# The mixer's arc tangent moved ahead of the sines on ScalarE, and its angle product moved up on GpSimd

**Trace summary.** The page is one execution under the profiler, slowest core; times in us unless marked ns, Lnnn a source line. Parts: engine busy times, 40 slices in busy tenths (PEclk is TensorE's granted clock), DMA queues, the critical chain, the costliest instruction groups (busy, mean ns, idle before and its releaser), DMA issues.

```text
span 761.5 us, 13660 instructions
## 1 busy us (share of the span) xinstructions
PE 639.1 (84%) x3768; PEld 470.9 (62%) x3768; DVE 552.3 (73%) x1706; ACT 373.1 (49%) x705; POOL 520.7 (68%) x656
## 2 busy tenths in 40 slices
PE   3379879999952678889999999898988989999991
PEld 2245558888841246556666757575755658898961
DVE  4665756565628989897989899989874556666638
ACT  1122215545423889686776766654212215454535
POOL 3787784666664876897879768876785735666650
PEclk9998989999985779999999999899999999999997
DMA  9511223333216000000000000000000133333228
GB/s 266 172 44 50 81 68 75 86 92 86 79 33 217 0 1 1 0 2 1 1 1 1 2 8 12 18 8 22 23 32 30 53 98 81 85 90 91 73 65 287
DMA packets 49368, 46.34 MB, mean 61 GB/s; under 512 B 8456, under 2 KB 42861, under 8 KB 49296
## 3 DMA queue, kind: packets, MB, share of 16 engines
q1 hardware_dynamic: 40592, 28.54, 13.7%
q0 software_dynamic: 8704, 16.93, 6.8%
HBM read 25.30 MB, written 21.19 MB: 61 GB/s over the span
## 4 chain that ended last, share of the span: by engine, by line
PE 37%; POOL 28%; issue 14%; DVE 12%; ACT 5%; DMA 2%; SPq 0%; POOLq 0%; DVEq 0%; ACTq 0%
POOL xs L717 12%; POOL ys L733 8%; PE ps_tr L1709 4%; PE ps_tr L2111 3%; PE ps_go L1709 2%; PE ps_go L2098 2%; POOL arena L551 1%; PE ps_tr L1897 1%; PE ps_go L2111 1%; PE ps_go L1880 1%; PE ps_go L1884 1%; PE ps_a L2085 1%; PE ps_a L2087 1%; PE ps_a L2086 1%; PE ps_b L2085 1%
## 5 line engine op out<-in xcount | busy, mean ns | idle before, releaser
L733 POOL DMA_INDIRECT ys<-arena,dest x144 | 140.8, 978 | 89.3 <-issue 64.7
L717 POOL DMA_INDIRECT xs<-rows,pos x128 | 127.7, 997 | 53.4 <-issue 35.8
L2111 PE MATMUL ps_tr<-w_down_e,arena 128*128 x384 | 50.7, 275 | 0.0
L1556 DVE TENSOR_TENSOR hid<-silu_a,ps_b 128x512 f32<-128x512 f32 x36 | 24.8, 688 | 34.6 <-ACT silu_a L1048 34.6
L1556 DVE TENSOR_TENSOR hid<-silu_a,ps_a 128x512 f32<-128x512 f32 x36 | 24.8, 688 | 34.6 <-ACT silu_a L1048 34.6
L1028 ACT ACTIVATE silu_a<-ps_a 128x512 f32<-128x512 f32 x32 | 19.1, 597 | 57.7 <-PE ps_a L2049 56.6
L2111 PEld LDWEIGHTS ps_tr<-w_down_e,arena 128*128 128x128 f32 x384 | 46.7, 192 | 0.0
L1523 DVE TENSOR_TENSOR hid<-silu_a,ps_b 128x512 f32<-128x512 f32 x32 | 21.9, 687 | 32.8 <-PE ps_b L2051 31.0
L1057 ACT ACTIVATE arena<-ps_go 128x512 f32<-128x512 f32 x72 | 42.6, 592 | 2.0 <-PE ps_go L2098 2.0
L2098 PE MATMUL ps_go<-ident,hid 128*128 128x128 f32 x288 | 43.2, 273 | 0.2
L2098 PEld LDWEIGHTS ps_go<-ident,hid 128*128 128x128 f32 x288 | 35.6, 140 | 10.0 <-DVE hid L1556 0.5
(11 more groups left out here) (362 smaller groups left out, 1978.2 us busy)
## 6 DMA issues: line engine op xcount, KB each, us to landing
arena<-xs SPq DMA_DIRECT2D x144, 65.0 KB, 1.9
rows<-ys SPq DMA_DIRECT2D x8, 512.0 KB, 3.7
arena<-ys SPq DMA_DIRECT2D x8, 512.0 KB, 7.4
ys<-arena,dest POOLq DMA_INDIRECT x144
x<-in_L_attn_x SPq DMA_DIRECT2D x8, 256.0 KB, 4.6
arena<-in_L_ffn_ew SPq DMA_DIRECT2D x4, 512.0 KB, 6.9
xs<-rows,pos POOLq DMA_INDIRECT x128
out<-x SPq DMA_DIRECT2D x8, 256.0 KB, 3.5
```

The source lines that it names most:

```text
L717: pool.indirect_dma_start(xs, bass.IndirectOffsetOnAxis(pos[:, n, i:i + 1], 0), rows[:, n * TT + i % TT, :], None).then_inc(scattered, 16)
L733: pool.indirect_dma_start(ys, bass.IndirectOffsetOnAxis(dest[:, i:i + 1], 0), y_out[:, p % YRING, j, :], None, bounds_check=2 * TOK - 1, o ...
L1556: dve.tensor_tensor(hid[:, p % 2, 0, :].rearrange("p (j h) -> p j h", j=2), silu_a[:, p % 2, :].rearrange("p (j h) -> p j h", j=2), ps_pai ...
L2111: r = pe.matmul(ps_answers(p)[:, j * P:(j + 1) * P], hid_t[:, p % 2, at:at + P], w_down_e[:, bass.ds(which[2 * p + j], 1), k, :].rearrange ...
```

**Timings so far.**

| | before |
|---|---|
| median of 3 runs | 763.34 us (762.33 to 764.08) |
| profiled execution, its own time | 763.2 us |
| its span | 761.5 us |
| busy: TensorE / VectorE / GpSimd / ScalarE | 639.1 / 552.3 / 520.7 / 373.1 us |
| mixer, 320 to 440 us, busy of 120 us: TensorE / VectorE / GpSimd / ScalarE | 113.4 / 108.2 / 97.8 / 88.8 us |
| one steady iteration (the third gate's silu starts at 384.34 and 420.56) | 36.2 us |
| VectorE's idle time in that iteration (0.65 before the scan of the turns, 1.08 before the third hidden product, 0.61 before the last state update) | 2.3 us |

**Reference program.**

```python
h = x + _mixer(_rmsnorm(x, norm1_w), ...)

def _mixer(x, ...):
    z, xBC, dt_raw = jnp.split(x @ in_proj_w.T, ...)
    u, Bm, Cm = split(silu(causal_conv4(xBC)))
    Bm = Bm / (norm(Bm) + EPS); Cm = Cm / (norm(Cm) + EPS)
    dt = jax.nn.softplus(dt_raw + dt_bias)
    A = jnp.exp(A_log)
    def step(carry, inp):
        w, ys = carry
        S = 1.0 / (1.0 + dt_t ** 2 * A)
        w = S * (w - dt_t * A * ys + dt_t * B_t * u_t)
        ys = ys + dt_t * w
        o = einsum('bhdn,bn->bhd', ys, C_t)
        return (w, ys), o
    ...
```

**Change tried.** Two steps move. On ScalarE `arctan` goes from behind the copies of an iteration to just behind `inverse_exp` and `h_start`, ahead of the load of the silu and sine tables; `h_start` goes ahead of that load too. On GpSimd `angle_in` goes from behind the routing steps to second place, just behind `bc_conv`. No instruction is added or taken away by hand.

```diff
@@ GpSimd @@
             def body(at):
                 do(bc_conv, at(-3))
+                do(angle_in, at(-3))
                 do(gated_output, at(-5), 1)
                 do(norms, at(-1))
                 do(route_scatter, early(at(-9)), 0)
                 do(route_rstd, at(-7))
                 do(route_scatter, early(at(-9)), 1)
-                do(angle_in, at(-3))
                 do(log_refs, at(-3))
@@ ScalarE @@
                 do(root, at(-5))
                 do(inverse_ln, at(-5))
                 do(inverse_exp, at(-5))
+                do(h_start, at(-7))
+                do(arctan, at(-5))
                 silu_sin_set(at)
                 do(sine_c, at(-6))
-                do(h_start, at(-7))
                 do(sine_b, at(-6))
                 do(silu_gate, at(-8), 0)
...
                 do(tm_copy, at(-6), 0)
                 do(silu_z, at(-5), 1)
                 do(tm_copy, at(-6), 1)
-                do(arctan, at(-5))
                 exp_ln_set(at)
                 do(zt_copy, at(-4))
                 do(decays, at(-5))
```

**Estimate beforehand.** The prediction took a loop through VectorE, GpSimd and ScalarE to set the mixer's period. It summed 763.3 + 12 (first four or so steady blocks) + 4 (last three) - 1 (first block) = 778 us, range 766 to 788.

**Outcome.** The edit cost 2.5% of the run time.

The changed kernel takes 781.4 us (median of 8 runs, 779.6 to 783.7) against 762.3 us for the kernel before in the same sessions (median of 8, 761.1 to 764.1): ratio 1.0248, 95% interval 1.0231 to 1.0266, 19 us slower.

A forecast was written before the change was run, and what follows sets the result against it.

The forecast's parts named there:

- such a loop: Mixer block, kernel before: a loop through VectorE, GpSimd and ScalarE sets the period of 36.2 us.
- the sine's delay less VectorE's idle time: Steady block: VectorE waits 5.2 us for the sine, absorbs 2.3 us idle, and the rest returns in every block.
- The term of a steady block: First four or so steady mixer blocks: 2.9 us lost in each, 12 us together.
- the arc tangent's table load: ScalarE, between GpSimd's product (ends 411.5) and the sine (415.9): 1.28 us counted on the path.
- The first block: First mixer block, before the loop closes: may win 1 us.
- The last three blocks: Last three steady blocks, with VectorE routing work between normalization and C features: about half the loss, 4 us.
- the first five blocks: First block may win 1 us; the first four or so steady blocks lose 12 us.
- the product's 1.27 us: GpSimd's angle product behind the convolution (done 410.19): takes 1.27 us, ends at 411.5, ahead of arc tangent and sine.
- the gain: TensorE's wait before the step width's projection: of 2.5 us taken from ScalarE's stretch, at most 1.16 us comes back.

**Why the prediction was right, and where its steps missed.**

The forecast was 778 us, slower, within 766 to 788; measured were 781.4 us. The main cause is the one that it named.

**The cause.** VectorE makes the features of C (the C features) from a sine that ScalarE works out. In the changed kernel ScalarE works on block n's sine only after the arc tangent of block n+1, which needs GpSimd's angle product, which stands behind GpSimd's convolution, which stands behind the spread of B and C, which needs VectorE's normalization; and VectorE waits for the sine before it can go on to the next normalization. That closes a loop. From the normalization to the C features the way grew from 9.5 to 13.9 us in a steady block, VectorE waited 4.5 us there, gave back the 2.3 us that it had stood idle elsewhere, and the block went from 36.2 to 38.4 us. Two runs show that it is this loop. With the sines alone put back ahead of the arc tangent, and one table load more, the kernel took 766.8 us: 14.6 of the 19 us came back, and no wait for the sine was left. With ScalarE's order as changed, but GpSimd's convolution cut by 5 us, the steady block was back at 36.1 us, the waits for the sine fell from 20.1 to 2.4 us, and the change cost 8.2 us instead of 19. One statement of the prediction needs a correction: it said that such a loop set the period already in the kernel before. There VectorE did not wait for the sine in a steady block (it ended at 410.09, the C features started at 410.70); the loop came to bind only with the change.

**Slack first, then price.** The prediction took the sine's delay less VectorE's idle time. This held in the steady block: with GpSimd's product moved up, the arc tangent left late and the sine made to wait for the product, VectorE waited 1.9 us a block, and the block took 36.5 us instead of 36.2. Over the whole kernel 12.8 us of such waits went with 765.7 us against 764.9 without them, but that is a net of 2.9 us lost in the first two blocks and a gain in the next ones, where TensorE waited less and ran less at its lower clock.

**The term of a steady block was too large: 2.9 us forecast, 2.2 measured.** The forecast put the sine 5.2 us late. It counted the arc tangent's table load, 1.28 us, behind the product. The trace shows the load at 422.69, ahead of the wait that ends at 426.36, so it costs nothing on this path. Against it the product took 1.71 us instead of 1.27. VectorE's wait came out as 4.5 us. The Trainium skill, SBUF — State Buffer, section "Summary: rules for kernel authors", says that a VectorE operation with two SBUF inputs and a GpSimd operation that reads SBUF block one another, the second until the first is done. The trace agrees: the product, started at 424.61, runs beside a two-input operation of VectorE that started at 424.37, and it is 0.44 us longer than where it ran undisturbed; the VectorE operation had 0.59 us left.

**The first block was mis-signed and the next ones were too cheap.** The forecast said that the first block may win 1 us before the loop closes, and gave each steady one 2.9 us. The first lost 5.0 us, the second 5.0, the next two 3.1 and 3.7. The late sine is there from the first block (VectorE waits 5.8 us for it up to 282.03, before 0.9), and in that block VectorE's late read of a PSUM bank holds a projection of TensorE for 4.1 us. In the second and third blocks VectorE waited only 0.75 and 0.74 us for the sine. With the sines put back ahead of the arc tangent the step from the first block to the second was as long (35.3 us, changed kernel 34.7, before 29.6), so the second block's 5 us are not shown to be the late sine's. In that run the early arc tangent itself waited 2.7 us for GpSimd's product just before this step and held up ScalarE's work behind it, a wait that the prediction did not price. And TensorE runs longer at 1.2 GHz: the granted clock of 240 to 320 us is 0.75 against 0.82, of 320 to 400 us 0.94 against 1.00, and over the whole execution 16 us more are run at the lower clock; TensorE's busy time for the same matmuls grew by 8.3 us. One such stretch follows one in which TensorE stood partly idle: in 298 to 306 us of the changed kernel it was busy 4.6 of 8 us, and in 306 to 315 us the granted clock was 0.54. The Trainium skill, TensorE: Matmul & The Clock Gate, section "Terms", puts the penalty at the throttled time times (1 - K/N), half of it here, for the 16 us an estimate of 8 us; the measured 8.3 us of TensorE agree.

**The last three blocks were too dear: 4 us forecast, 0.35 measured.** There VectorE has routing work between the normalization and the C features, so that it reaches them later by itself. The gap to the kernel before was 18.98 us at the fifth block's C features and 19.33 us at the eighth's. The forecast had 11 us for the first five blocks, 8 too few, and 4 us for the last three, nearly 4 too many; the errors cancel in part, and that the total came nearer than its terms is luck.

**GpSimd's half was not free.** The forecast charged the product's 1.27 us to the sine alone. With only the product moved up, and ScalarE's order as before, the kernel took 764.9 us, 2.5 us more: the gated output comes behind the product, and in one early block TensorE waited 3.8 us for it instead of 0.4. In the changed kernel that wait does not appear, so these 2.5 us are not shown to be a part of the 19.

**Little of the gain came.** The forecast allowed at most TensorE's 1.16 us a block. In the run with the sines put back the wait before the step width's projection was gone and the steady block took 35.6 us, 0.6 us less; over the last four blocks together it was 1.2 us (151.5 us before, 150.3 us). More than that was lost in the first blocks.

**What stays open.** With the arc tangent early, the first blocks ran at a lower granted clock in all three kernels that had it (0.75 to 0.77 in 240 to 320 us, against 0.82 to 0.85 in the four with it late), also where the sine was not late. TensorE's busy time for the same matmuls was 4.2 us longer than before with the sines put back, where 4.5 us stayed lost, and 6.0 us longer by the change with the short convolution, where 8.2 us stayed. No run held the clock fixed, so how much of what stayed is the clock, and how much the arc tangent's own wait and the other order of waits in the first blocks, is not shown.

**What to carry to other kernels.**

When a step moves up in one engine's static order, ask what now stands behind it, and follow what the moved step waits for through the other engines. If that chain comes back to the engine that waits, compare its length with what the engine does meanwhile: the difference, less the idle time that the engine has, is paid in every block. A wait that shows up in a trace is no cost by itself: 1.9 us of waiting for the sine made a steady block 0.3 us longer, as most of it fitted into idle time. And price the first blocks of a pipeline by themselves: here they lost 5 us each and a steady block 2.2, and in one of them TensorE had no other work ahead of a late product.

**What the runs showed of the hardware.**

- A table load of ScalarE goes ahead of the wait of the activation that needs it: load at 422.69, activation at 426.36 after 2.39 us of waiting. Where the activation waited longer than the load took, the load cost nothing.
- A switch of tables took 1.28 us and no more: load at 427.67, the sine at 428.96. The Trainium skill, ScalarE: Activation LUTs, section "What ACT_TABLE_LOAD costs", gives about 1283 ns for the load, with which the trace agrees, and about 1380 ns of draining besides, which this trace does not show; the measurement decides.
- TensorE's granted clock differs between two orders of the same work: 16 us more at 1.2 GHz with the change (granted 0.930 of 778.6 us against 0.939 of 761.5 us), and 8.3 us more of busy time. One such stretch (granted 0.54 in 306 to 315 us) came right behind 8 us in which TensorE was busy 4.6.
